# Two cross-attention layers: twelve places for probabilities and value products of four or five key tiles at a time

## What was changed

The places for probabilities go from 8 to 12 (each holds one half of a key tile), so `main` lets scores run 6 key tiles ahead of values instead of 4. `burst` wants the rest of the unit in equal parts of at most 5 tiles: 5, 4, 4 instead of 3, 3, 3, 2, 2. A wait for values counts 400 ns more when fewer tiles are ready than wanted and a score could be made. The background may overdraw its budget to -6000 instead of -2500. The estimates change, with new ones for when a result is seen (`SEEN`) and for what follows an instruction (`AFTER`), and the output projections get other due times. The DMA scratch is set to 2048.

```diff
@@ maximum
-        self.vector_free = max(self.vector_free, end + self.HOP) + self.REDUCE
-        self.ring_free[bank] = self.vector_free + self.HOP
+        self.vector_free = max(self.vector_free, end + self.SEEN) + self.REDUCE
+        self.ring_free[bank] = self.vector_free + self.AFTER + self.HOP
@@
-    DRAIN, LOAD, HOP = 95, 107, 100
-    SCORE, MAX, EXP, REDUCE, VALUE = 213, 168, 560, 523, 427
+    DRAIN, LOAD, HOP, SEEN = 70, 107, 100, 205
+    SCORE, MAX, VALUE = 213, 168, 427
+    EXP, REDUCE, AFTER = 493, 483, 90
@@ main_products
-            todo.append((start + 2 * NT, start + 6, ("o", z)))
+            due = start + (UB - 3) * NT
+            todo.append((due if z >= B else min(due, (L0 - 4 + UB * z) * NT - 2), start + 6, ("o", z)))
@@ score
-        self.scalar_free = max(self.scalar_free, end + self.HOP) + self.EXP
-        self.score_free[n % 2] = self.scalar_free + self.HOP
-        self.exp_end[s, half] = self.scalar_free
+        self.scalar_free = max(self.scalar_free, end + self.SEEN) + self.EXP
+        self.exp_end[s, half] = self.scalar_free + self.AFTER
+        self.score_free[n % 2] = self.exp_end[s, half] + self.HOP
@@ burst
-        want = min(left, 2 if left == 4 else 3)
+        want = -(-left // -(-left // 5))
@@ main
-        total, s, half, places = self.UNITS * NT, 0, 0, 4
+        total, s, half, places = self.UNITS * NT, 0, 0, 6
...
-            elif work_wait == 0 and self.budget > -2500:
+            elif work_wait == 0 and self.budget > -6000:
...
-                    waits.append((value_wait, 2))
+                    waits.append((value_wait + (400 if n < want and score else 0), 2))
@@ cross_attention_pair
-    PLACES = 8
+    PLACES = 12
@@ kernel
-    nc = bacc.Bacc("TRN2", target_bir_lowering=False, num_devices=1)
+    nc = bacc.Bacc("TRN2", target_bir_lowering=False, num_devices=1, dynamic_dma_scratch_size=2048)
```

## The computation

```python
def lora(x, W, A, B): return x @ W + 2.0 * (x @ A @ B)

def layer0(x, ctx):                      # x 4x256x512, ctx 4x1601x512
    q = lora(x, Wq, Aq, Bq)              # 32 heads of 16
    k, v = lora(ctx, Wk, Ak, Bk), lora(ctx, Wv, Av, Bv)   # 8 heads of 16, each for 4 query heads
    attn = softmax(q @ k.T / sqrt(16))
    return x + lora(attn @ v, Wo, Ao, Bo)

def layer1(x, ctx, mask):
    Q, K, V = x @ Wq.T + bq, ctx @ Wk.T + bk, ctx @ Wv.T + bv   # 32 heads of 16 each
    scores = where(mask != 0, Q @ K.T / sqrt(16), -inf)
    y = x + softmax(scores) @ V @ Wo.T + bo
    return (y - mean(y)) / sqrt(var(y) + 1e-5) * ln_g + ln_b
```

## Where the time went without the edit

| | before |
|---|---|
| median of 3 runs | 1840.78 us |
| profiled execution | 1840.43 us |
| its span | 1838.6 us |
| TensorE busy | 1720.4 us (94%) |
| VectorE busy | 1266.7 us (69%) |
| ScalarE busy | 1032.9 us (56%) |
| GpSimd busy | 186.5 us (10%) |

### Profiler output for the unedited kernel

How to read it: one execution, slowest core, us unless ns; L and a number is a source line. 1 busy time by engine, 2 the same in 40 slices (tenths; PEclk the granted TensorE clock), 3 DMA queues, 4 the chain that set the end, 5 groups by cost and what they waited for, 6 DMA issues and landing times.

```text
span 1838.6 us, 43746 instructions
## 1 busy us (share of the span) xinstructions
PE 1720.4 (94%) x18340; PEld 1171.1 (64%) x18340; DVE 1266.7 (69%) x2743; ACT 1032.9 (56%) x1880; POOL 186.5 (10%) x268
## 2 busy tenths in 40 slices
PE   6699999999999999988999999999999999999985
PEld 3557556675665766655666677767777677767742
DVE  1677777776778787866765677767776777768731
ACT  0055656665666566655654565656665566656651
POOL 1010112002120011021110100001000100001001
PEclk8789999999999999998999999999999999999985
DMA  7822335303362222243523545343544246424400
GB/s 191 250 55 36 64 82 147 64 20 82 82 165 41 34 64 62 37 136 76 104 48 58 104 59 113 43 56 52 106 69 57 41 57 128 57 36 61 57 1 12
DMA packets 65029, 138.12 MB, mean 75 GB/s; under 512 B 12540, under 2 KB 49436, under 8 KB 64832
## 3 DMA queue, kind: packets, MB, share of 16 engines
q1 hardware_dynamic: 64832, 135.33, 36.2%
HBM read 97.84 MB, written 34.89 MB: 72 GB/s over the span
## 4 chain that ended last, share of the span: by engine, by line
PE 86%; DMA 3%; DVE 3%; SPq 2%; ACT 2%; issue 2%; POOL 1%; POOLq 0%; ACTq 0%
PE value L916 22%; PE ring L873 13%; PE work L824 12%; PE work L804 11%; PE score L898 9%; PE score L893 8%; PE work L849 3%; PE work L947 3%; DMA q_stack<-few_rows 2%; PE ring L861 2%; SPq L1351 2%; PE work L832 2%; ACT p_sb L982 1%; PE ring L926 1%; DVE chunk_max L1082 1%
## 5 line engine op out<-in xcount | busy, mean ns | idle before, releaser
L982 ACT ACTIVATE p_sb<-score 124x512 f32<-124x512 f32 (+1 forms) x1664 | 941.8, 597 | 680.4 <-PE score L893 323.8
L1082 DVE TENSOR_REDUCE chunk_max<-ring 128x1 f32<-128x402 f32 x2048 | 1065.7, 569 | 322.4 <-PE ring L873 305.1
L873 PE MATMUL ring<-k_stack,q_stack 64*128 64x402 f32 x2048 | 774.9, 450 | 20.5 <-DVE chunk_max L1082 9.7
L916 PE MATMUL value<-p_sb,v_sb 124*32 124x256 f32 x6656 | 445.4, 391 | 17.4 <-ACT p_sb L982 17.0
L893 PE MATMUL score<-q_stack,k_stack 64*124 64x512 f32 (+1 forms) x832 | 382.5, 514 | 27.7 <-DMA q_stack<-few_rows 26.1
L873 PEld LDWEIGHTS ring<-k_stack,q_stack 64*128 64x128 f32 x2048 | 350.8, 188 | 77.4 <-DVE chunk_max L1082 33.1
L898 PE MATMUL score<-q_stack,k_stack 64*124 64x256 f32 (+1 forms) x1664 | 371.9, 330 | 11.2 <-DMA q_stack<-few_rows 10.4
L824 PE MATMUL work<-wv,ctx_sb 64*124 64x128 f32 x3840 | 377.8, 280 | 2.0 <-ACT v_sb L1004 1.0
L824 PEld LDWEIGHTS work<-wv,ctx_sb 64*124 64x124 f32 x3840 | 347.4, 188 | 9.3 <-PE work L824 3.7
L804 PE MATMUL work<-ctx_sb,wk 64*128 64x402 f32 x1280 | 302.8, 511 | 7.8 <-DMA ctx_sb<-ctxT 7.0
L916 PEld LDWEIGHTS value<-p_sb,v_sb 124*32 124x32 f32 x6656 | 180.2, 110 | 185.1 <-issue 65.4
(11 more groups left out here) (67 smaller groups left out, 574.5 us busy)
## 6 DMA issues: line engine op xcount, KB each, us to landing
k_stack<-k_dram SPq DMA_DIRECT2D x288, 200.1 KB
k_dram<-k_parts SPq DMA_DIRECT2D x60, 402.0 KB, 2.6
ctx_sb<-ctxT SPq DMA_DIRECT2D x24, 992.0 KB, 7.5
k_dram<-k_parts SPq DMA_DIRECT2D x20, 395.0 KB, 2.6
q_stack<-few_rows SPq DMA_DIRECT2D x256, 2.0 KB
wq<-l_Wq SPq DMA_DIRECT2D x2, 1024.0 KB, 10.0
xt_sb<-xT SPq DMA_DIRECT2D x4, 512.0 KB, 11.1
wo<-l_Wo SPq DMA_DIRECT2D x2, 1024.0 KB, 9.4
```

The source lines that it names most:

```text
L873: engine.matmul(ring[bank_of["max", u, half, m]][:, 0:MW], q_stack[rows, u % 3, j, q * P:(q + 1) * P], k_stack[rows, 2 * (z % 3) + (u % 2 ...
L916: done = engine.matmul(value_bank[32 * j:32 * j + 32, 0:S], v_sb[0:tn, seq % 2, i, head * VW:head * VW + 32], p_sb[0:tn, (2 * n + j % 2) % ...
L982: engine.activation(p_sb[0:tn, n % PLACES, :], score_bank[n % 2][0:tn, :], ACT.Exp, scale=SCALE).then_inc(s_exp, 1)
L1082: engine.tensor_reduce(chunk_max[:, u % 2, half, m // NM, m % NM:m % NM + 1], ring[bank_of["max", u, half, m]][:, 0:MW], AX.X, ALU.max)\
```

## On the chip

The kernel now needs 2.5% less time.

| | before | after |
|---|---|---|
| median | 1841.38 us (1839.41 to 1846.35, 4 runs) | 1795.09 us (1793.7 to 1797.1, 4 runs) |
| span of the profiled execution | 1838.6 us | 1791.9 us |

The ratio after to before is 0.9745, with a 95% interval of 0.9723 to 0.9768: 46 us less.

The account below looks back on a forecast made before the run. TensorE was taken as the bound, busy 1720.4 of 1838.6 us. 110 fewer value bursts save 37 us, with waits and smaller DMA scratch at zero: 1840.8 - 37 = 1804 us, range 1782 to 1828.

Parts of the forecast that it names:

- That TensorE is the bound: Whole kernel: TensorE busy 1720.4 of 1838.6 us, so only shortening its own queue or its waits moves the end.
- The price of a burst: Around each burst of value products: about 0.34 us for draining and reloading the array in another tiling.
- The number of bursts: Value products: 320 bursts before, 192 after; 128 fewer worth 44 us, taken as 110 fewer, 37 us.
- The step that failed: Whole kernel: 110 fewer value bursts give the 37 us gain, while TensorE's waits change by zero net.
- The waits were taken as zero net: On TensorE: scores' 36.5 us for q_stack, either way by some 10 us, and values' 17.0 us: zero net.
- The wait for probabilities: Values on TensorE wait 17.0 us for exponentials; more places and measured estimates may trim it a little.
- The strongest way to the other side: Almost every one of 64 units waits some 1.5 us for q_stack: 70 us against 44, near 1865 us; slower 0.08.

## Looking back

### Why the prediction of 1804 us held, and where its reasons did not

The kernel was forecast to fall from 1840.8 to 1804 us by 110 fewer bursts of value products, with the waits unchanged. It fell to 1795.09 us, 0.9745 of before. The size and the direction were right; the cause was right only in part, so that the size fits is partly luck: the bursts do save about 30 us, but one stretch of waits takes most of that back, and waits and stalls that were put at zero net carry most of the gain.

**The main cause is the list's estimates of latency.** The order of all engines' work is fixed by a planner before the kernel runs. The old estimates count a score bank as free 973 ns after its score begins (213 for the product, 100 until its result is seen, 560 for the exponential, 100 until TensorE may go on), the new ones 1101 (213, 205, 493, 90, 100). The trace before has 488 ns for a score's record, 37 to the start of its exponential where ScalarE was idle, 597 for the exponential and 53 to the next score in that bank: 1175 ns, still more than the new estimates count. With the old estimates the planner puts scores into TensorE's in-order queue before their bank is free, and everything behind them stands. The new estimates alone, with eight places and the old bursts, took the kernel before to 1812.7 us (0.9837), in spite of 38 bursts more: scores that started right after their bank was emptied fell from 436 to 229, and the wait for the `q_stack` transfer from 36.5 to 13.8 us. With the old ones back the kernel after took 1845.78 us (1.0048), and with the latencies taken out of the new ones, which leaves 906 ns, 1861.3 us (1.0092). New rates with new latencies were tried, old rates with new latencies were not.

**That TensorE is the bound, and that only its queue and its waits matter,** fits: it was busy 94% of the span before and after. But its time also depends on its granted clock, which the prediction left out. Its mean rose from 0.959 to 0.968, most of all by the last unit (0.50 before, 1.00 after).

**The price of a burst** was read from the timeline as 0.34 us. Splitting 88 bursts of the kernel after lengthened its span by 30.8 us, 0.35 us each, and by the ratios to before 0.43 us each. That was about right, and rather low.

**The number of bursts** was taken from the rule for bursts as 320 before and 192 after, with 110 saved in practice. The traces have 361 and 274, 87 fewer: both kernels break many bursts early. At 0.34 us that is 30 us and not 37.

**The step that failed is that these bursts are the gain, with the waits at zero net.** The new rule and twelve places alone save 83 bursts and still took 1854.13 us, 1.0095 of before: the wait for `q_stack`, the small transfer of the maxima, rose from 36.5 to 51.4 us and the mean granted clock fell from 0.959 to 0.947. And the whole change with the old rule for bursts, 72 bursts more, took 1788.32 us (0.9737), as fast as with the new one. The saving is real but does not stay: outside the ninth to the sixteenth unit the new rule has 61 bursts fewer than the old one and is 25 us faster, 0.41 us per burst. In those eight units it takes 238.8 us against 212.9, for 15.0 us of waits for `q_stack`, 4.5 us for keys, and a granted clock of 0.93 against 1.00. Why this list meets the transfers so badly there is open. The longest of these waits, 8.9 us, is for a `q_stack` transfer issued 4.2 us after the context loads of 992 KB began to be issued, in a stretch (515 to 534 us) in which that DMA queue takes 83.5% of the 16 engines' time.

**The waits were taken as zero net, and were not.** The waits of TensorE that were looked at fell by 23 us net (`q_stack` 36.5 to 23.4, probabilities 17.0 to 0.4, keys up by 7). Others were not looked for because they have no idle time on TensorE: a score held by its bank stands behind products whose modelled ends cover the gap, as at 359 us, where no product starts for 0.49 us and TensorE counts as busy. Such gaps show on the weight loads: the one at 359.41 us has 0.32 us of idle time before it, put down to the exponential. The Trainium skill, page "Trainium Kernel Development and Optimization", section "Performance Expectations", warns that matmul busy time is a bad measure of how close a kernel is to its roofline, because matmuls are pipelined, and names the busy share of weight loads, besides the use of peak FLOPs, as a good one. This case agrees with the first half: the same products keep TensorE busy for 1720.4 us in the kernel before, of 1838.6, and for 1716.2 us in the slower kernel without latencies, of 1860.7. It bears out the second half poorly: the share of weight loads was 65% with the old estimates put back at a span of 1849.3 us and 64% in the kernel with the estimates alone at 1805.3 us.

**The wait for probabilities was worth more than its 17 us.** The prediction let it be trimmed a little. Of the 17.0 us, 12.1 are in the last two units of the kernel before, where TensorE waits 0.7 us for ScalarE at every tile. There its granted clock then falls to 0.50, and the last unit takes 30.9 us instead of 16.1 after: a third of the whole gain of 46.7 us. A tile takes 2.49 us there against 1.33 after; waiting in turn accounts for 0.42 us of that and the lower clock for 0.74. This wait goes with the 400 ns that a short burst counts: the three kernels without them have 17.0 to 19.2 us of it and 27 to 31 us for the last unit, the seven with them at most 1.6 us and 16 to 18 us, whatever their places and estimates.

**The strongest way to the other side** was that scores which run further ahead would wait for `q_stack` in almost every unit and add 70 us. With the change made without its estimates that wait rose from 36.5 to 51.4 us, and the kernel became 0.95% slower. But it rose by a few long waits, 19 of up to 11.4 us instead of 17 of up to 9.3, and not by a short one in almost every unit.

**The remaining gain.** The 400 ns against short bursts add to the estimates (0.9791 against 0.9837, intervals that just touch; the list has 45 bursts fewer), and without the twelve places the whole change takes 1799.63 us (0.9776), so they bring about 6 us, within the noise of the two intervals. The background's limit, the due times and the smaller DMA scratch were not tried alone.

**How far the sum closes.** Where the old estimates were put back or the latencies taken out, held scores, `q_stack` waits and bursts add up to 61 and 71 us, against 57 and 69 measured. For the whole change they give 56 us against 47, and for the estimates alone 55 against 33. The counts overlap and leave out the time at the lower clock; they point to the cause and do not add up to the time.

### What to carry to other kernels

Where a planner fixes the order on an in-order engine, the latencies it assumes between engines can be worth more than its rules, as here: measure, for each buffer, the whole turn from a product's start to the next use of its bank, and compare it with what the planner counts. Before counting a saving per burst, count the bursts in the trace, and compare the kernels stage by stage afterwards; a saving spread over the whole kernel can be lost in one stretch of waits. Read the granted clock of each stretch too: a wait on the bounding engine can cost more than its own length. Look for stalls in the starts of instructions and on the weight loads, since modelled ends hide them in the busy time.

### What the runs showed of the hardware that was not expected

- A pair of tiling changes around a burst (64 rows by 128 columns to 124 by 32 and back, or on to 128 by 128) costs 0.35 to 0.43 us: 0.35 by the span of the kernel with 88 bursts split, 0.43 by its ratio, 0.41 where the clock was full in both traces.
- Exponentials of 124x512 that follow each other start 494 ns apart (median) but each is busy for 597 ns, and its bank is given to the next score only 53 ns after its end. A rate and a turnaround have to be two numbers; one number of 560 is wrong for both.
- 88 extra bursts in an otherwise fixed order cost 31 to 38 us, while 72 extra bursts from another rule cost nothing in sum, since the other order lost 26 us less in one stretch of transfer waits and lower clock.
- TensorE waited some 0.7 us for ScalarE at each value tile and was busy 3.97 of 6 us (1770 to 1776 us of the kernel before); then its granted clock fell to 0.50, the level of 1.2 GHz. A value tile's records then span 1.08 us instead of 0.64, and the last unit took 30.9 us where the kernel after, at full clock, took 16.1.
